# The steps of all 64 tiles written out, in place of a loop on each engine

### What is the reference?

```python
x = x + _L0_xattn_ref(_layernorm(x), ctx, ctx, Wq, bq, Wk, bk, Wv, bv, Wo, bo)   # 16 heads of 32, 64 keys
x = x + _L0_ffn_ref(_layernorm(x), w_freq_real, w_freq_imag, bias)

# attention
q = query @ Wq.T + bq; k = key @ Wk.T + bk; v = value @ Wv.T + bv
scores = jnp.einsum('bqhd,bkhd->bhqk', q, k) / np.sqrt(HEAD_DIM).astype(np.float32)
out = jnp.einsum('bhqk,bkhd->bqhd', jax.nn.softmax(scores, axis=-1), v).reshape(B, -1, EMBED_DIM)
return out @ Wo.T + bo

# frequency layer
y_freq = jnp.einsum('bnd,do->bno', jnp.fft.fft(x, axis=-1), w)
y = jnp.real(jnp.fft.ifft(y_freq, axis=-1))
return y + bias
```

### Which lines change?

The helper `steps` no longer makes a loop with a register; it calls `step(0, k)` for every k up to 63, on each of the five engines. With b = 0 all addresses, tile numbers and semaphore values are Python integers. The order of the operations on each engine is the same.

```diff
-        def steps(eng, step, first):
-
-            for k in range(first, TPB):
-                step(0, k)
-            with eng.Fori(1, B - 1) as b:
-                for k in range(TPB):
-                    step(b, k)
-            for k in range(TPB * (B - 1), TILES):
+        def steps(step, first, end=TILES):
+
+            for k in range(first, end):
                 step(0, k)
...
-            steps(sp, step, TPB)
+            steps(step, TPB)
...
-            steps(pool, step, TPB)
+            steps(step, TPB)
...
-            steps(act, step, TPB)
+            steps(step, TPB)
...
-            steps(dve, step, TPB)
+            steps(step, TPB)
...
-            steps(pe, step, TPB)
+            steps(step, TPB)
```

### Where does the old version spend its time?

The page is one execution under the profiler, slowest core; times in us unless marked ns, Lnnn a source line. Parts: engine busy times, 40 slices in busy tenths (PEclk is TensorE's granted clock), DMA queues, the critical chain, the costliest instruction groups (busy, mean ns, idle before and its releaser), DMA issues.

```text
span 717.0 us, 18244 instructions
## 1 busy us (share of the span) xinstructions
PE 646.3 (90%) x6108; PEld 336.5 (47%) x6108; DVE 624.7 (87%) x914; ACT 423.1 (59%) x562; POOL 591.3 (82%) x661
## 2 busy tenths in 40 slices
PE   2875777798989999999999999999999999999896
PEld 2652564344445444444444444444444444445442
DVE  3676799989888999998989898999898998999964
ACT  3534775667565766665666666566766755655631
POOL 3787885898887988899998999998999999886543
PEclk8998899999999999999999999999999999999999
DMA  8674577999999999999999999999999999999984
GB/s 317 232 201 90 96 144 138 183 205 220 219 192 222 222 223 223 214 207 221 221 221 214 221 220 215 212 218 224 223 220 219 217 213 216 179 212 177 200 160 132
DMA packets 418599, 145.26 MB, mean 203 GB/s; under 512 B 405123, under 2 KB 406787, under 8 KB 418309
## 3 DMA queue, kind: packets, MB, share of 16 engines
q1 hardware_dynamic: 418564, 144.83, 97.2%
HBM read 25.77 MB, written 16.78 MB: 59 GB/s over the span
## 4 chain that ended last, share of the span: by engine, by line
SPq 27%; DVE 19%; PE 15%; issue 14%; DMA 13%; POOL 8%; ACT 3%; DVEq 1%; POOLq 0%; ACTq 0%
DMA rows<-in_x_dram 8%; SPq L394 6%; PE ps_ffn L1257 5%; SPq L387 5%; SPq L380 4%; SPq L348 4%; DMA n2T<-n_parts 4%; PE ps_q L1221 4%; SPq L354 4%; PE ps_proj L1246 4%; DVE most L953 3%; DVE o_parts L815 3%; POOL n_parts L453 3%; DVE rows L938 1%; DVE prob_parts L989 1%
## 5 line engine op out<-in xcount | busy, mean ns | idle before, releaser
L1257 PE MATMUL ps_ffn<-ffn,n2T 128*128 128x512 f16 x732 | 168.5, 380 | 22.3 <-DMA n2T<-n_parts 21.5
L1221 PE MATMUL ps_q<-WqT,n1T 128*128 128x512 f16 x768 | 178.7, 383 | 4.9 <-DVE WqT L851 2.9
L453 POOL TENSOR_TENSOR n_parts<-n,n_parts 128x512 f16<-128x512 f32 x125 | 152.4, 1237 | 32.0 <-ACT n_parts L600 32.0
L709 ACT ACTIVATE prob<-shifted,factors 128x1024 f32<-128x1024 f32 x64 | 73.5, 1148 | 176.0 <-DVE shifted L959 176.0
L1246 PE MATMUL ps_proj<-WoT,oT 128*128 128x512 f16 x744 | 170.7, 379 | 4.7 <-DMA oT<-o_parts 4.7
L1257 PEld LDWEIGHTS ps_ffn<-ffn,n2T 128*128 128x128 f16 x732 | 67.2, 98 | 122.2 <-DMA n2T<-n_parts 35.7
L532 POOL TENSOR_TENSOR rows<-rows,bias_rows 128x512 f32 (+1 forms) x64 | 115.3, 1802 | 0.0
L1221 PEld LDWEIGHTS ps_q<-WqT,n1T 128*128 128x128 f16 x768 | 70.4, 98 | 86.2 <-issue 5.3
L1246 PEld LDWEIGHTS ps_proj<-WoT,oT 128*128 128x128 f16 x744 | 68.4, 98 | 78.7 <-DMA oT<-o_parts 5.2
L989 DVE SCALAR_TENSOR_TENSOR prob_parts<-prob,prob_parts 128x1024 f16<-128x1024 f32 x64 | 95.3, 1489 | 5.8 <-ACT prob_parts L715 5.8
L453 POOL TENSOR_TENSOR q_parts<-q_sum,q_parts 128x512 f16<-128x512 f32 x64 | 86.4, 1350 | 0.0
(11 more groups left out here) (128 smaller groups left out, 799.0 us busy)
## 6 DMA issues: line engine op xcount, KB each, us to landing
rows<-in_x_dram SPq DMA_DIRECT2D x32, 512.0 KB, 4.1
out_dram<-rows SPq DMA_DIRECT2D x31, 512.0 KB, 3.5
ctx_raw<-in_ctx_dram SPq DMA_DIRECT2D x1, 1024.0 KB, 5.4
weight_raw<-in_Wk_dram SPq DMA_DIRECT2D x1, 1024.0 KB, 7.9
ffn<-in_Wq_dram SPq DMA_DIRECT2D x1, 1024.0 KB, 10.1
ahead<-in_w_halves_dram SPq DMA_DIRECT2D x1, 1024.0 KB, 14.0
mirror<-in_w_halves_dram SPq DMA_DIRECT2D x1, 1024.0 KB, 15.9
weight_raw<-in_Wv_dram SPq DMA_DIRECT2D x1, 1024.0 KB, 11.3
```

The source lines that it names most:

```text
L453: return pool.tensor_tensor(to, whole, high, ALU.subtract)
L1221: last = pe.matmul(ps_q[:], n1T[:, t % 2, left, c], WqT[:, right, c], start=(c == 0 and i == 0), stop=(c == C - 1 and i == 2))
L1257: last = pe.matmul(ffn_bank(b, t)[:], n2T[:, t % 2, left, c], ffn[:, right, c], start=(c == 0 and i == 0), stop=(c == C - 1 and i == 2))
```

### How long did it take before?

| what | value |
|---|---|
| time, median of 3 runs | 722.68 us (718.05 to 723.33) |
| profiled execution, its own time | 718.84 us |
| profiled span | 717.0 us |
| PE matmul busy | 646.3 us (90%) |
| VectorE busy | 624.7 us (87%) |
| GpSimd busy | 591.3 us (82%) |
| ScalarE busy | 423.1 us (59%) |
| instructions in the span | 18244 |
| packets of the main DMA queue | 418564, 97.2% of 16 engines' span |

### Did it help?

The edit cost 2.6% of the run time.

| | before | steps written out |
|---|---|---|
| time, median | 721.82 us (6 runs, 718.05 to 723.33) | 740.22 us (6 runs, 736.46 to 741.2) |
| ratio | 1 | 1.0255, 95% interval 1.0228 to 1.0282 |
| profiled execution, its own time | 718.84 us | 740.16 us |
| profiled span | 717.0 us | 738.4 us |
| instructions in the span | 18244 | 16280 |

What follows compares the result with a forecast made beforehand. The prediction took all parts of the loop to run close to their limits together, with PE waiting mostly for n2's transpose through the SyncE queue and full DMA engines. It summed 722.7 + 4 = 727 us, range 713 to 740.

Steps and rivals of the forecast that it cites:

- The argument that nothing on TensorE's own loop was to be gained: In the loop, PE lacks 0.42 us a step, mostly waiting for n2's transpose, not for its own loop.
- The number of fetches: Whole program: 19 and 16 instruction packets, 0.43 MB, become an estimated two to three times as many.
- the size given to them: Loop's 48 steps: 0.27 us longer each would be 13 us; only 4 us of it was counted.
- The discount: Four steps behind the loop's exit are few, engines leave together there: a third of 13 us counted, 4 us.
- The undiscounted 13 us: Loop: fetches delay transposes in all 48 steps as in those four, 736 us; slower by over 1%: 0.38.
- the way to a faster end: Loop: register waits on SyncE, DVE, POOL hold n2 back; 703 us, half 713; faster by over 1%: 0.18.

### Why was the prediction wrong?

The prediction was 727 us with a range of 713 to 740, and it held a time within 1% for the likeliest; the kernel takes 740.22 us against 721.82 us, 18.4 us more. It named the mechanism, that more instructions must be fetched through full DMA engines and delay the transposes, and missed its size.

**Main cause.** TensorE's instructions, that the loop of eight steps fetched once, are now fetched all the way through: 49 blocks of 16 KB in place of 19. Around each of them the transposes, which run through the same DMA engines all the time, halt for about a microsecond (starts of their packets fall from about 300 to 32 and 35 in half a microsecond), and TensorE waits for the transposed tiles, 18.8 us more between 220 and 600 us. Steps in which a block is fetched take 10.29 us, the others 9.55 us. Written out on TensorE alone, the kernel takes 739.97 us, against 719.76 us before, 20.2 us more and so all of the loss. With all loops kept, but TensorE's body sixteen steps long so that it is fetched again in each round (53 blocks), it takes 739.32 us. No constant had to replace a register for the loss.

**The argument that nothing on TensorE's own loop was to be gained** held. Its shortest steps are 9.17 us in the kernel after and also 9.17 us where it keeps its loop and the other four engines are written out; before, it waits 9.4 us for the transpose of n2 between 220 and 600 us, over half of the 17 us that it lacks there at 0.42 us a step.

**The number of fetches** was right: two to three times as many packets were estimated; they went from 35 to 78, 2.2 times.

**The step that failed is the size given to them.** The prediction read 9.87 us a step in the four written-out steps at the end, against 9.60 in the loop, which makes 13 us over 48 steps, and then counted a third, 4 us, because four steps right behind the loop's exit seemed a poor sample. The steps after take 10.10 us, 0.50 more over 39 steps, or 19.4 us. The discount was a guess from no row. The undiscounted 13 us was too small also, and the sample didn't measure the fetches: in the kernel after the same four steps, with as many fetches, take 37.6 us, 9.41 each, less than a step of the loop before. That the sample pointed the right way was in part luck. Those four steps load no rows, which is a likely reason, not a shown one. The same trace held a better sample of the same regime: the first round of the loop, with five fetches, a sixth just ahead of it, and the loads of rows, took 80.1 us against 76.2 to 77.6 us for the later ones, and 80.1 / 8 is 10.0 us a step.

**What the removed register work gives** was named as the way to a faster end: the waits of SyncE, VectorE and GpSimd against registers hold n2 back, with 713 us if their removal closed half of the gap. This was sound. With TensorE's loop kept and the other four engines written out, the kernel takes 711.33 us, 8.4 us less than before, and TensorE's waits for n2 halve, from 9.4 to 4.7 us. With TensorE written out as well nothing of this is left: 740.22 us for all five, 739.97 us for TensorE alone, 10.10 and 10.07 us a step. So the two effects don't add up: counted from 711.33 us, writing out TensorE too costs 28.9 us, not 20.2. A likely reason is that behind the fetches the DMA engines set the pace and a sooner request is not served sooner; this was only argued.

**Other explanations.** That sooner DMA issues from SyncE disturb the order of the queue is ruled out: with SyncE alone written out the kernel takes 718.06 us (ratio 0.9987, interval 0.9964 to 1.001). That as many additional bytes cost this much in any form is ruled out as well: 48 additional loads of 8 KB in one packet each gave 720.53 us, and 48 copies of 16 KB, cut to 1 KB pieces, 720.96 us. Why a fetch of instructions halts the other packets where an ordinary packet of 8 KB does not stays open, as does the part that the size of 16 KB has in it.

The view that shows the cause at once is the number of packets of the instruction queues in a stretch inside the loop. For the kernel after, 200 to 500 us, next to the larger wait for rows of VectorE there:

```profile
q8 instruction: 22, 0.36, 0.5%
...
DVE stats L960 <- DMA rows<-in_x_dram: 37.1, 15, 3.4
```

Before, the queue had 1 packet and this wait was 17.4 us. VectorE is not the bottleneck; the wait shows that rows come later too (a load of rows lands 4.6 us after its issue in the median, 4.1 us before).

### What carries over to other kernels?

Look for the instruction queues in the DMA view of a stretch, not of the whole span, before a loop is written out. TensorE's loop body of eight steps fetched nothing after its first round, and where DMA engines are full each block fetched may cost more than its bytes: 0.67 us for 16 KB here, net. Decide for each engine by itself: here the four smaller streams written out gave 8.4 us (which of ScalarE, VectorE and GpSimd gave it was not tried), and the largest, TensorE's, lost 20.2 us. Its loop is better kept, with a body short enough to stay (eight steps, an estimated 97 KB, stayed; sixteen did not). When the trace before holds a stretch that already runs the new regime, use its rate in full, and choose the stretch whose other work is the same.

### What did the runs show of the hardware?

- A fetch of 16 KB for TensorE lasts about 1.0 us as a packet (0.9 to 1.6), and for about 1 us the starts of transpose packets fall from about 300 to 32 and 35 in half a microsecond, with packets of 256 bytes lasting over 1 us. A fetch of 8 KB for another engine had them fall to 98 in one half microsecond; an ordinary packet of 8 KB (about 0.4 us) left them at 315 to 337.
- TensorE's loop body of eight steps, an estimated 97 KB (29 blocks for 39 steps written out), is fetched in the first round and kept over the five others; one of sixteen steps is fetched again in every round, 33 blocks for the same 39 steps.
- The other engines' blocks on q14 are 8 KB. Written out, those four engines add 13 of them, and the kernel became faster all the same.
